# Six blocks and two outputs ahead of the position picks in the first phase's loop

**Trace summary.** The page is one execution under the profiler, slowest core; times in us unless marked ns, Lnnn a source line. Parts: engine busy times, 40 slices in busy tenths (PEclk is TensorE's granted clock), DMA queues, the critical chain, the costliest instruction groups (busy, mean ns, idle before and its releaser), DMA issues.

```text
span 2605.3 us, 58817 instructions
## 1 busy us (share of the span) xinstructions
PE 2198.6 (84%) x17578; PEld 1801.7 (69%) x17578; DVE 1733.6 (67%) x4109; ACT 1540.2 (59%) x4488; POOL 1172.2 (45%) x1375
## 2 busy tenths in 40 slices
PE   4678888888887888858997899999999999999995
PEld 2566666666666666647996777777777777777774
DVE  4466777676776677643334677787777777777873
ACT  3466666666666665622334767676766666677760
POOL 3244444444444444431224555455555555555541
PEclk9799999999999999978998899999999999999996
DMA  2644344343443333337774011101111111111121
GB/s 80 182 114 114 114 114 114 110 110 113 113 110 100 106 101 97 104 93 212 229 231 116 21 30 40 36 24 36 40 40 40 40 36 38 30 40 37 22 27 41
DMA packets 326350, 221.13 MB, mean 85 GB/s; under 512 B 31328, under 2 KB 303776, under 8 KB 326304
## 3 DMA queue, kind: packets, MB, share of 16 engines
q1 hardware_dynamic: 310848, 173.62, 24.4%
q0 software_dynamic: 14368, 46.42, 6.6%
q10 hardware_dynamic: 1088, 0.52, 0.1%
HBM read 189.80 MB, written 34.22 MB: 86 GB/s over the span
## 4 chain that ended last, share of the span: by engine, by line
PE 31%; issue 30%; POOL 19%; DVE 9%; ACT 5%; DMA 4%; SPq 1%; POOLq 1%; DVEq 0%; ACTq 0%
POOL xs L828 5%; PE PD L1824 4%; PE PM L1833 4%; POOL v_sb L803 3%; PE PA L1985 3%; POOL rst L767 3%; PE PD L2105 2%; PE PA L2119 2%; PE PD L2119 2%; DMA ws<-cw_rows 2%; PE PD L1854 2%; POOL er L916 2%; PE PD L1748 1%; DVE nw L1239 1%; DVE v_sb L1244 1%
## 5 line engine op out<-in xcount | busy, mean ns | idle before, releaser
L916 POOL TENSOR_TENSOR er<-er,rrc 128x480 f32<-128x480 f32 x256 | 259.1, 1017 | 403.4 <-DVE rrc L1406 403.4
L1076 ACT ACTIVATE er<-er,nmx 128x120 f32<-128x120 f32 x1024 | 389.2, 385 | 59.2 <-DVE nmx L1363 58.2
L1024 ACT ACTIVATE er<-er,zk 120x128 f32<-120x128 f32 x1024 | 307.4, 387 | 140.3 <-DMA er<-scratch 139.9
L1824 PE MATMUL PD<-pT_hid,v_sb 120*64 120x128 f32 x3840 | 283.8, 296 | 43.9 <-DVE pT_hid L1304 25.8
L1824 PEld LDWEIGHTS PD<-pT_hid,v_sb 120*64 120x64 f32 x3840 | 225.7, 147 | 76.3 <-DVE pT_hid L1304 27.9
L1833 PE MATMUL PM<-wout_sb,oT 128*128 128x128 f32 x1024 | 161.2, 309 | 111.7 <-DVE oT L1323 111.7
L1833 PEld LDWEIGHTS PM<-wout_sb,oT 128*128 128x128 f32 x1024 | 138.7, 212 | 127.4 <-DVE oT L1323 116.4
L803 POOL TENSOR_TENSOR v_sb<-v_sb,rkh 120x1024 f32<-120x1024 f32 x64 | 119.7, 1902 | 219.9 <-DVE sel L1547 210.4
L1304 DVE SCALAR_TENSOR_TENSOR pT_hid<-er,PD 120x512 f32<-120x512 f32 x256 | 167.0, 683 | 64.9 <-ACT er L1024 40.3
L1076 ACT ACTIVATION_READ_ACCUMULATOR er<-er,nmx 128x1 f32 x1024 | 195.6, 191 | 0.0
L1359 DVE TENSOR_TENSOR er<-PD,mask_sum 128x480 f32<-128x480 f32 x256 | 164.2, 641 | 24.4 <-PE PD L1855 22.6
(11 more groups left out here) (314 smaller groups left out, 6144.6 us busy)
## 6 DMA issues: line engine op xcount, KB each, us to landing
er<-scratch SPq DMA_DIRECT2D x256, 240.0 KB, 4.3
ab<-scratch SPq DMA_DIRECT2D x256, 128.0 KB, 3.0
ws<-w_all POOLq DMA_DIRECT2D x74, 384.0 KB, 3.5
ws<-cw_rows SPq DMA_DIRECT2D x64, 256.0 KB, 4.8
xs_in<-xs SPq DMA_DIRECT2D x75, 128.0 KB, 3.3
ys<-ys_sb SPq DMA_DIRECT2D x74, 128.0 KB, 2.3
x_in<-x_kept SPq DMA_DIRECT2D x17, 256.0 KB, 2.6
x_in<-x SPq DMA_DIRECT2D x16, 256.0 KB
```

The lines of the kernel that those rows point to most:

```text
L916: pool.tensor_tensor(blk, blk, rrc[:, n % RING, :].unsqueeze(2).broadcast_to([128, HB, SC]), ALU.mult).then_inc(pnorm, 1)
L1024: last = nc.scalar.activation(row, row, ACT.Tanh, bias=zk[:, head:head + 1])
L1076: last = nc.scalar.activation(row, row, ACT.Exp, bias=nmx[:, n % RING, i:i + 1], scale=-1.0, accum_out=rsm[:, n % RING, i:i + 1])
L1824: last = pe.matmul(dst[64 * (i % 2):64 * (i % 2) + 64, (i // 2) * S:(i // 2 + 1) * S], v_sb[:, b, h * DH:(h + 1) * DH], pT[:, (2 * k + i % ...
```

**Timings so far.**

| what | before |
|---|---|
| median of 3 runs | 2607.2 us (2603.13 to 2613.38) |
| profiled execution, its span | 2606.93 us, 2605.3 us |
| PE, DVE, ACT, POOL busy | 84%, 67%, 59%, 45% |
| L1304, weighted block, DVE | x256, mean 683 ns |
| L828, scatter, POOL, in the chain that ended last | 5% of the span |
| one trip, from one first block of LEAD to the next | 624.98 to 692.26 us |

**Computes.**

```python
f_q, f_k, f_v = _project(q, ...), _project(k, ...), _project(v, ...)   # layernorm, then @ W_in, 16 heads
dots = jnp.einsum('bhnd,bhmd->bhnm', f_q, f_k)
attn = dots / (qn * kn.transpose(0, 1, 3, 2) + COS_EPS)
out = jnp.einsum('bhnm,bhmd->bhnd', attn, f_v)
return out.transpose(0, 2, 1, 3).reshape(b, n, h * d) @ W_out + b_out
...
x = x + jnp.tanh(g_xattn[0]) * _L0_xattn_ref(_layernorm(x), ctx_1024, ctx_1024, ...)
x = x + jnp.tanh(g_ffn[0]) * _L0_ffn_ref(_layernorm(x), ...)           # top 2 of 8 experts
...
```

**Patch.** The part of the attention that is done at the end of a trip grows from four blocks to six and takes two of the eight outputs with it, on all four engines that serve it; the picks, the scatter and the loads of the next input stay behind it. The four parts of the next input's statistics move from steps 5, 7, 11 and 13 to 9, 11, 15 and 17.

```diff
@@ -38,7 +38,8 @@
 EARLY = 4
 T_LAG, AV_LAG = 6, 8
 L0B_LATE = 2
-LEAD = 4
+LEAD, LEAD_OUT = 6, 2
+NORMS_AT = 9, 11, 15, 17
 D_HALVES = 7
 STEPS = 25
 UNIT_AT = {5: 0, 8: 1, 10: 2, 12: 3, 14: 4}
@@ -111,7 +112,7 @@
 
 
 A_JOBS = {"L0A": 2 + MT, "KT": 2 * NB, "F0": 3, "F0K": 3 + 2 * NB, "XF": 1, "X": 2 * X_TRIP} | {stage: len(a) for stage, (a, d) in WOVEN.items()}
-D_JOBS = {"L0A": 2 * NB, "LEAD": LEAD, "L0B": BLK + 2 * NB - LEAD, "F0": 2, "F0K": 2, "F0Y": 2, "X": 2 * X_TRIP, "XL": 1} | {stage: len(d) for stage, (a, d) in WOVEN.items()}
+D_JOBS = {"L0A": 2 * NB, "LEAD": LEAD + LEAD_OUT, "L0B": BLK + 2 * NB - LEAD - LEAD_OUT, "F0": 2, "F0K": 2, "F0Y": 2, "X": 2 * X_TRIP, "XL": 1} | {stage: len(d) for stage, (a, d) in WOVEN.items()}
 ROUTER_JOB = {"F0": 1, "F0K": 3}
 M_JOBS = {"KT": 3, "L0B": 1, "F0": 1, "F0K": 4, "CF": 1, "C": 2, "CL": 2, "FX": 1}
 LN1 = {"stat": NB, "aggr": NB, "rstd": 2}
@@ -239,7 +240,7 @@
 
 def later(job):
 
-    return job - LEAD
+    return job - LEAD - LEAD_OUT
 
 
 def kt_job(at, j):
@@ -600,19 +601,24 @@
                                  rows[p].unsqueeze(0).broadcast_to([64, NB, S])).then_inc(ab_loaded[k % 2], 16)
 
             def s_lead(g, at):
-                for n in range(LEAD):
-                    sp.wait_ge(d_done, at("d_done", s_job(n) + 1))
-                    load_logs(g, n + RING)
+                for k in range(2 + LEAD_OUT):
+                    if k >= 2:
+                        sp.wait_ge(d_done, at("d_done", av_job(k - 2) + 1))
+                        load_scales(g, k)
+                    for n in (2 * k, 2 * k + 1):
+                        if n < LEAD:
+                            sp.wait_ge(d_done, at("d_done", s_job(n) + 1))
+                            load_logs(g, n + RING)
 
             def s_l0b(g, at):
-                for k in range(2 * NB):
-                    if k >= 2:
+                for k in range(1 + LEAD_OUT, 2 * NB):
+                    if k >= 2 + LEAD_OUT:
                         sp.wait_ge(d_done, at("d_done", later(av_job(k - 2)) + 1))
                         load_scales(g, k)
-                    for n in (2 * k + RING, 2 * k + RING + 1):
-                        if RING + LEAD <= n < BLK:
-                            sp.wait_ge(d_done, at("d_done", later(s_job(n - RING)) + 1))
-                            load_logs(g, n)
+                    for n in (2 * k, 2 * k + 1):
+                        if LEAD <= n < BLK - RING:
+                            sp.wait_ge(d_done, at("d_done", later(s_job(n)) + 1))
+                            load_logs(g, n + RING)
 
             def s_w(g, at):
 
@@ -1305,23 +1311,28 @@
                                                er[0:SC, s % RING, :], 1.0, bank(at, job)[0:SC, :],
                                                ALU.add, ALU.mult).then_inc(d_done, 1)
 
+            def scaled_output(at, k, job):
+
+                dve.wait_ge(ab_loaded[k % 2], at("ab_in", 32 * (k // 2 + 1)))
+                nc.vector.tensor_tensor(oT[:, k % 2, :, :], bank(at, job).rearrange("p (m q) -> p m q", m=NB),
+                                        ab[:, k % 2, :, :], ALU.mult).then_inc(d_done, 1)
+
             def v_lead(g, at):
                 dve.wait_ge(scaled, 3)
                 for s in range(LEAD):
                     weighted(at, s, s_job(s), s)
+                    if s >= 3 and s % 2 == 1:
+                        scaled_output(at, (s - 3) // 2, av_job((s - 3) // 2))
 
             def v_l0b(g, at):
-                for s in range(LEAD - 1, BLK + 4):
-                    if LEAD <= s < BLK:
+                for s in range(LEAD, BLK + 4):
+                    if s < BLK:
                         weighted(at, s, later(s_job(s)), s - LEAD)
-                    if s >= 3 and s % 2 == 1 and (s - 3) // 2 < 2 * NB:
-
-                        if s in (5, 7, 11, 13) and at.section == ATTN0:
-                            input_norms(at.before(), (5, 7, 11, 13).index(s))
+                    if s % 2 == 1 and (s - 3) // 2 < 2 * NB:
+                        if s in NORMS_AT and at.section == ATTN0:
+                            input_norms(at.before(), NORMS_AT.index(s))
                         k = (s - 3) // 2
-                        dve.wait_ge(ab_loaded[k % 2], at("ab_in", 32 * (k // 2 + 1)))
-                        nc.vector.tensor_tensor(oT[:, k % 2, :, :], bank(at, later(av_job(k))).rearrange("p (m q) -> p m q", m=NB),
-                                                ab[:, k % 2, :, :], ALU.mult).then_inc(d_done, 1)
+                        scaled_output(at, k, later(av_job(k)))
                 if at.section == ATTN0:
                     lower_parts(at.coming("L0A"))
                 residual(at, x1, x1)
@@ -1856,27 +1867,41 @@
                 up.then_inc(d_full, 1)
                 low.then_inc(d_full, 1)
 
+            def add_output(at, k, job):
+
+                if k == 0:
+                    m_bank(at)
+                pe.wait_ge(d_done, at("d_done", job + 1))
+                project_out(k, wout_sb)
+
+            def weigh_values(at, k, job, needs):
+
+                pe.wait_ge(vs_ready, at("vs", k // 2 + 1 - NB))
+                attention_out(d_bank(at, job, needs + 1), k).then_inc(d_full, 1)
+
             def t_lead(g, at):
                 pe.wait_ge(scaled, 3)
                 pe.wait_ge(a_done, at("a_done"))
-                for s in range(0, LEAD, 2):
-                    key_scores(s // 2, d_bank(at, s_job(s)), d_bank(at, s_job(s + 1)))
+                for s in range(LEAD):
+                    if s % 2 == 0:
+                        key_scores(s // 2, d_bank(at, s_job(s)), d_bank(at, s_job(s + 1)))
+                    if s >= 5 and s % 2 == 1:
+                        k = (s - 5) // 2
+                        add_output(at, k, av_job(k))
+                    if s >= 3 and s % 2 == 1:
+                        k = (s - 3) // 2
+                        weigh_values(at, k, av_job(k), s_job(2 * k + 1))
 
             def t_l0b(g, at):
-                for s in range(LEAD - 1, BLK + 4):
-                    if LEAD <= s < BLK and s % 2 == 0:
+                for s in range(LEAD, BLK + 4):
+                    if s < BLK and s % 2 == 0:
                         key_scores(s // 2, d_bank(at, later(s_job(s))), d_bank(at, later(s_job(s + 1))))
-                    if s >= 5 and s % 2 == 1 and (s - 5) // 2 < 2 * NB - L0B_LATE:
+                    if s % 2 == 1 and (s - 5) // 2 < 2 * NB - L0B_LATE:
                         k = (s - 5) // 2
-                        if k == 0:
-                            m_bank(at)
-                        pe.wait_ge(d_done, at("d_done", later(av_job(k)) + 1))
-                        project_out(k, wout_sb)
-                    if s >= 3 and s % 2 == 1 and (s - 3) // 2 < 2 * NB:
+                        add_output(at, k, later(av_job(k)))
+                    if s % 2 == 1 and (s - 3) // 2 < 2 * NB:
                         k = (s - 3) // 2
-                        pe.wait_ge(vs_ready, at("vs", k // 2 + 1 - NB))
-                        dst = d_bank(at, later(av_job(k)), later(s_job(2 * k + 1)) + 1)
-                        attention_out(dst, k).then_inc(d_full, 1)
+                        weigh_values(at, k, later(av_job(k)), later(s_job(2 * k + 1)))
                 if at.section == ROUTED:
                     finish_l0b(at)
```

**Outcome.** Faster: a run takes 1.3% less time than it did.

| | median | range | profiled span |
|---|---|---|---|
| before (beside the runs of after) | 2610.01 us | 2603.13 to 2613.38 | 2605.3 us |
| after | 2574.95 us | 2569.96 to 2582.25 | 2573.7 us |

The ratio is 0.9869 (95% interval 0.9847 to 0.9891): 35 us less. Later runs had other medians of before (2611.35 and 2614.21 us), so kernels are compared by their ratio to the runs of before that were taken beside them.

What follows compares the result with a forecast made beforehand. In the first phase VectorE's order was taken to bound the trip until TensorE does from 640 to 657 us. Of 5 us gained about 2.4 are kept, times 15 trips 36 us: 2571 us, range 2532 to 2601.

Steps and rivals of the forecast that it cites:

- 2.4 us a trip: First phase: of the 5 us by which output 2 comes earlier, about 2.4 are kept by output 7; 15 trips give 36 us.
- the step from which the forecast drew its gain: End of trip: outputs 0 and 1 and blocks 4 and 5 ahead of the picks bring output 2 about 5 us earlier.
- a companion step: Next input's statistics go four steps down, so output 1 need not wait behind x_in; no separate size given.
- a price of some 2 us: Statistics at step 9: x_in, asked for only behind the positions, lands near 643, so they still wait some 2 us.
- GpSimd's scatter replaces x_in as the limit: Input's normalisation: GpSimd, started at 636.7, ends its root at 652.7 to 654; about 2.4 of 5 us are kept.
- The other side: Steps 15 and 17: late normalisation delays next input's turned tiles by 1 us a trip, 2622 us; slower by over 0.5% 0.06.

**Why the prediction was right about the time and wrong about where it came from.**

**The time.** 2571 us was forecast and 2574.95 us measured, within the range, in the direction forecast. 2.4 us a trip was forecast to be kept, and the first phase's 15 trips became 26.1 us shorter, 1.7 a trip. That the two totals are only 4 us apart is luck: the step from which the forecast drew its gain lost time here, and a companion step brought more than the whole.

**Main cause.** The forecast gave the gain to the order of the work: two more blocks and two outputs ahead of the picks, with the later statistics as a companion. That step failed. The gain is from the later statistics. VectorE works in its program's order, and before it stood at step 5 for x_in (42.4 us in ten trips) with output 1 behind it. With only the statistics moved to steps 9, 11, 15 and 17, and nothing else changed, the kernel took 2562.7 us, a ratio of 0.9815 to the kernel before, and its statistics did not wait for x_in at all. The whole change has the ratio 0.9869, and the two intervals do not meet. The phase took 991.6 us with the statistics moved alone, against 1034.9 before and 1008.8 after. In the phase TensorE waited for VectorE's outputs 111.5 us before, 92.5 after and 78.8 with the statistics moved alone.

The move has two parts, and they were not tried apart. The statistics at steps 9 and 11 ended the wait for x_in. The normalisation at steps 15 and 17 also comes later for GpSimd's root: VectorE's wait for that root in the phase was 11.9 us before (8 trips) and 2.4 us (1 trip) with the move alone. By these sizes the wait for x_in is the larger part.

**What the six blocks do.** They cost time here: 17 us of the phase, and 12 us between the medians, 2574.95 and 2562.7 us. With six blocks and the statistics at steps 7, 9, 11 and 13 the kernel took 2660.9 us, 1.9% slower than before. The forecast saw that x_in is asked for only behind the picks and put a price of some 2 us on it, without setting that against what six blocks bring. x_in went from 8.7 to 15.2 us behind the trip's first weighted block, since SyncE must first load ab for output 3, which waits for output 1, and then do three stores, two of which wait for the picks. The loads of er and ab for later blocks stand behind it too. When the picks alone were put back in front of output 0, x_in was still asked for at 15.3 us, the ratio was 0.9883 and the phase 1012.0 us. When the three stores were put earlier as well, x_in was asked for 1.0 us sooner, the ratio fell to 0.9842 and the phase to 1003.6 us. So the order of SyncE's stores carries 8.4 of the 20.4 us between 1012.0 and the 991.6 of four blocks. The other 12.0 were not separated; x_in still stands behind output 1 in that kernel.

**What gives back the lead.** Output 2 was forecast 5 us earlier and output 7 only 2.4, because "GpSimd's scatter replaces x_in as the limit". That step failed too. After the change GpSimd's root started at 638.91 in the trip shown, and VectorE came for it at 642.38 without a wait, while x_in was waited for 3.13 us in the same trip. Over the phase VectorE waited 2.6 us for that root, in 2 trips, and between 400 and 1200 us 21.5 us for x_in, in ten. So x_in had not been replaced. GpSimd's chain had the forecast's length (16 us from positions to root), but VectorE was later at step 15 (29.6 us behind the first block in the median) than the root (28.5). The limit does lie close behind: with x_in and c_in asked for by ScalarE, VectorE waited 1.12 us for the root in one trip. Taking the wait for x_in out by statistics from step 11 on only uncovered a wait of 3.03 us for ab, and the kernel took 2580.6 us.

**Sizes.** Positions were forecast at 11.7 us behind the first block and came at 11.9 in the median; x_in's statistics at 18 and came at 18.8; output 7 at 31.2 and came at 32.3. Output 0 was forecast at 4.2 us and came at 6.6: behind the fourth block it now waits for ab (1.64 us in the trip shown), a load that had been hidden under the picks. Output 1 was forecast at 8.8 and came at 10.5, waiting for TensorE's values, which stand behind the projection of output 0.

**The other side.** A delay of the next input's turned tiles by late normalisation did not appear: they came 1.5 us earlier, by `xT_lo` (33.4 for 34.9 us).

**What to carry to other kernels.**

When a change has two halves, ask of each what it does alone: here one gave 1.85%, and with the other added 1.3% was left. An engine that stands in order for a load should be given that work late enough for the load to have landed, which here was a matter of four step numbers. Before moving a producer later, follow every in-order queue that waits for it, the DMA-issuing one first: loads that need nothing from it stand behind that wait too.

**What the runs showed of the hardware.**

The picks cost less after, which the forecast did not have. In the trips shown here of before and of the kernels with the picks behind the fourth block, a pick runs beside GpSimd's addition of the bias to x and takes 1.30 us, where it takes 0.18 alone. Before (from the timelines of VectorE and GpSimd), and then after:

```profile
622.47 7.48 POOL L803 TENSOR_TENSOR v_sb<-v_sb,rkh 120x1024 f32<-120x1024 f32 x4 [14.01 <-DVE sel L1547]
629.91 1.26 POOL L815 TENSOR_TENSOR x<-x_in,bias_sb 128x512 f32<-128x512 f32 x1
629.92 1.30 DVE L1630 SCALAR_TENSOR_TENSOR pick<-rank,prob 128x32 f32<-128x32 f32 x1
631.14 0.18 DVE L1628 SCALAR_TENSOR_TENSOR pick<-rank,spot 128x32 f32<-128x32 f32 x1
```

```profile
621.88 0.18 DVE L1641 SCALAR_TENSOR_TENSOR pick<-rank,prob 128x32 f32<-128x32 f32 x1
```

From the first pick to the end of the last part it was 3.0 us before (629.10 to 632.08) and 1.2 us after (621.78 to 622.94). In the phase VectorE was busy 695.4 us before, 691.6 with the statistics moved alone and 673.0 after. So the six blocks saved VectorE some 20 us of work and the kernel was still slower by them. The slow pick ends within 0.05 us of GpSimd's instruction, as if it had been held until that ended; so does the first pick (629.10, 0.90 us), whose end at 630.00 is that of GpSimd's work on v_sb at 629.95. The Trainium skill (SBUF — State Buffer, Who interferes with whom) says that a VectorE instruction with two SBUF inputs contends with a GpSimd instruction that reads SBUF; this trace agrees, since a pick has two such inputs, rank and spot or prob.
